# Head of a two-layer graph network on one core: normalisation factors on GpSimd, first convolutions in succession, another order of VectorE in the second iteration

## The chip, the core and the metric

The kernel runs on one core of a Trainium2 chip. The metric is the device time of one execution in microseconds, and the time of a kernel is the median of its runs. The core has five instruction queues that matter here: TensorE (PE in the rows; PEld is its weight load), VectorE (DVE), ScalarE (ACT), GpSimd (POOL) and SyncE (SP), which issues most DMA transfers. Each works through its own list in the written order. An instruction that needs another engine's result waits on a semaphore, and everything behind it on its own engine waits with it.

## The reference, cut to what matters

```python
# x: (32, 256, 128), adj: (32, 256, 256), all fp32
h  = relu(bn1(conv1d(xc, conv1_w, 0)))            # xc = x transposed, 1 tap
h  = bn2(conv1d(h, conv2_w, 8))                   # 17 taps
x_conv = relu(h + xc)
s  = x @ w_se.T + b_se
A  = exp(-(sq[:, :, None] + sq[:, None, :] - 2 s s^T)) * adj
msg = relu(x @ w_msg.T + b_msg);  x_nmp = A @ msg
gi = concat(x_conv, x_nmp) @ w_ih.T + b_ih;  gh = x @ w_hh.T + b_hh
r, z = sigmoid(gi_r + gh_r), sigmoid(gi_z + gh_z)
n  = tanh(gi_n + r * gh_n)
x  = layernorm(x + (1 - z) * n + z * x)
h  = (1 + eps) * x + adj @ x
x  = layernorm(x + relu(h @ W1 + b1) @ W2 + b2)
# bn(h, g, b, m, v): scale = g / sqrt(v + EPS); h * scale + (b - m * scale)
```

## The kernel before, in words

The 32 graphs are worked on as 16 pairs (PAIRS), 512 columns each, and the 17-tap convolution in 8 quads of two pairs. Nearly every product is done with three matmuls, since each fp32 operand is split in two parts, "hi" (a rounded copy, made by ScalarE) and "lo" (the rest, a subtraction on VectorE): x_hi and x_lo, w_hi and w_lo, v_hi and v_lo, xc and xn for the gates. Only the neighbour product of the first two pairs, the adjacency product and the messages use plain fp32 matmuls. The order on every engine is written out by hand.

**The head.** PE turns the weights and the first x pairs, through PSUM. `turn_x(k)` turns pair k, `copy_x(k)` on ScalarE writes x_hi and xT, `split_x(k)` on VectorE x_lo, `first_conv(k)` on PE is the 1-tap convolution, and `first_conv_out(k)` on ScalarE writes its normalised result to `hs`. That needs `bn_scale` and `bn_shift`, five small steps from the loaded vectors. Before, both normalisations are worked out together, four steps on VectorE and the power on GpSimd, once all eleven vectors (`vecs`) have landed. The 17-tap weights become 38 blocks in eleven "waves": `turn_wave` or `mix_wave` on PE, `copy_wave` on ScalarE (w_hi), `split_wave` on VectorE (w_lo).

**The 17-tap convolution of quad q** is evaluated at seven points. `v_unit_first`, `v_differences`, `v_unit_last` and `v_other` on VectorE build `v_t` from `hs`. `v_first` and `v_second` split it. PE runs `point_minus(q, a)` and `point_plus(q, a)`, 15 matmuls each. `copy_minus`, `conv_pair` and `conv_sum` add the results into `yc`. `conv_first` and `conv_second` make xc_hi and xc_lo for `conv_gates`.

**Iteration i of the main loop** (15 of them) finishes pair i's gates and, from i = 1, the second layer of pair i-1. For pair i: `turn_lr` and `copy_rows` (the state's factors), `distances` on PE, `exponential` on ScalarE, `mask` on VectorE (times adjT, which `turn_adj` has transposed), `neighbours` on PE, and the gates. `new_gate`, ScalarE's tanh, a subtraction on GpSimd and `state_out` on VectorE give the state yT. For pair i-1: `turn_y` on PE, `ln1_tiles` and `join_halves` on VectorE, two steps on GpSimd, `ln1_apply` on ScalarE, `aggregate` on PE. `message_second(k)` makes the lo part of the messages of pair k, for pairs 2 to 14.

## Time and profile before

| | |
|---|---|
| median of 3 runs | 406.45 us (405.03 to 408.05) |
| profiled execution, own time | 406.03 us |
| its span, first to last instruction | 404.1 us |
| mean granted TensorE clock | 0.994 |
| busy: PE, DVE, ACT, POOL | 383.2, 355.2, 271.4, 184.7 us |

The busy times are taken within the span. The time of an execution is 1.9 us more than its span, for what lies around it. A PE row's duration is that of the matmul from start to modelled end, so consecutive rows overlap; the distance from start to start is what one costs in a stream.

### The profile page before, as it was taken

The numbers are of one execution on the slowest core, as the hardware profiler recorded it, in microseconds if no ns is written. First come the engines' busy times: TensorE is split into PE (matmuls) and PEld (weight loads), VectorE is DVE, ScalarE is ACT, GpSimd is POOL, SyncE is SP. The second block draws the span as 40 slices with busy tenths as digits, with TensorE's granted clock in tenths as the row PEclk, the third lists the DMA queues.
The fourth block names the chain that finished last, engine by engine and source line by source line (L and its number), as shares of the span: only waits on it lengthen the run. The fifth ranks groups of instructions, "written<-read, shape, count | busy, mean of one in ns | idle before, by whom it ended". The sixth has DMA issues, their size and how long they took to land.

```text
span 404.1 us, 7105 instructions
## 1 busy us (share of the span) xinstructions
PE 383.2 (95%) x2354; PEld 336.6 (83%) x2354; DVE 355.2 (88%) x752; ACT 271.4 (67%) x540; POOL 184.7 (46%) x349
## 2 busy tenths in 40 slices
PE   7999987999999999999999999999999999999984
PEld 6889875888889988888889988888889987888753
DVE  6799886899988998899988998899988997796795
ACT  2566465577686777767686777767686776757253
POOL 4142024263554818273554817273554827271624
PEclk9999998999999999999999999999999999999999
DMA  8922112040303013030303012302002020000001
GB/s 230 213 40 44 37 28 52 0 80 27 80 26 65 16 43 64 28 79 28 79 28 67 18 40 61 81 0 66 14 26 54 17 64 2 26 2 26 0 28 52
DMA packets 66442, 19.47 MB, mean 48 GB/s; under 512 B 59700, under 2 KB 66247, under 8 KB 66279
## 3 DMA queue, kind: packets, MB, share of 16 engines
q1 hardware_dynamic: 66110, 17.77, 19.1%
q10 hardware_dynamic: 168, 1.12, 0.8%
q0 software_dynamic: 128, 0.13, 0.4%
q8 instruction: 19, 0.31, 0.3%
q14 instruction: 17, 0.13, 0.1%
HBM read 14.82 MB, written 4.19 MB: 47 GB/s over the span
## 4 chain that ended last, share of the span: by engine, by line
DVE 42%; PE 36%; issue 11%; ACT 7%; POOL 4%; DVEq 0%; ACTq 0%; POOLq 0%
PE ps L1634 7%; PE ps L1426 6%; PE ps L1428 6%; PE ps L1427 6%; DVE yc L1067 4%; DVE st L1148 3%; DVE st L1154 2%; POOL rstd L578 2%; DVE yT L1141 2%; DVE r_t L1139 2%; DVE g L1016 2%; DVE r_t L1131 2%; DVE r_t L1134 2%; DVE amask L1110 2%; ACT x L799 2%
## 5 line engine op out<-in xcount | busy, mean ns | idle before, releaser
L1426 PE MATMUL ps<-v_hi,w_hi 128*128 128x256 f32 x272 | 81.1, 298 | 1.9 <-DVE v_lo L1039 1.9
L1427 PE MATMUL ps<-v_lo,w_hi 128*128 128x256 f32 x272 | 77.6, 285 | 0.0
L1428 PE MATMUL ps<-v_hi,w_lo 128*128 128x256 f32 x272 | 77.4, 285 | 0.0
L618 POOL TENSOR_TENSOR r_t<-xT,r_t 128x512 f32<-128x512 f32 x15 | 19.2, 1278 | 96.9 <-ACT r_t L776 96.9
L1426 PEld LDWEIGHTS ps<-v_hi,w_hi 128*128 128x128 f32 x272 | 51.3, 189 | 5.4 <-DVE v_lo L1039 2.1
L1427 PEld LDWEIGHTS ps<-v_lo,w_hi 128*128 128x128 f32 x272 | 51.4, 189 | 0.4
L1428 PEld LDWEIGHTS ps<-v_hi,w_lo 128*128 128x128 f32 x272 | 51.4, 189 | 0.0
L585 POOL TENSOR_TENSOR late<-x,b_row 128x512 f32<-128x512 f32 x14 | 18.1, 1294 | 39.5 <-DVE v_t L1005 39.5
L578 POOL TENSOR_TENSOR rstd<-var,minus_half 128x4 f32<-128x4 f32 x29 | 33.8, 1167 | 0.0
L1634 PE MATMUL ps<-adjT,x 128*128 128x256 f32 x128 | 31.0, 385 | 3.0 <-ACT x L799 2.1
L1067 DVE SCALAR_TENSOR_TENSOR yc<-m_pm,ls,yc 128x512 f32<-128x512 f32 x48 | 33.8, 747 | 0.0
L591 POOL TENSOR_TENSOR adjT<-adjT,diag 128x512 f32<-128x512 f32 x16 | 20.3, 1268 | 29.0 <-DVE yT L1141 28.9
L1704 PE MATMUL ps<-gin,hidden 128*128 128x128 f32 x256 | 31.4, 275 | 0.4 <-ACT hidden L817 0.4
L1704 PEld LDWEIGHTS ps<-gin,hidden 128*128 128x128 f32 x256 | 30.0, 192 | 0.8 <-ACT hidden L817 0.6
L1634 PEld LDWEIGHTS ps<-adjT,x 128*128 128x128 f32 x128 | 23.4, 191 | 8.5 <-ACT x L799 4.7
L799 ACT ACTIVATE x<-ps,shift,rstd 128x128 f32<-128x128 f32 x56 | 21.1, 457 | 8.8 <-POOL shift L580 8.5
L825 ACT ACTIVATE late<-late,shift,rstd 128x128 f32<-128x128 f32 x60 | 24.6, 485 | 2.2 <-POOL shift L580 2.2
L727 ACT ACTIVATE ps<-ps 128x1024 f32<-128x1024 f32 x16 | 16.1, 1008 | 14.6 <-PE ps L1598 14.6
L744 ACT ACTIVATE v_hi<-v_t 128x552 fp32r<-128x552 f32 (+1 forms) x32 | 19.5, 609 | 7.1 <-DVE v_t L1005 7.0
L1039 DVE TENSOR_TENSOR v_lo<-v_t,v_hi 128x552 fp32r<-128x552 f32 (+1 forms) x32 | 21.1, 660 | 1.8 <-ACT v_hi L744 1.1
L1426 PE MATMUL ps<-x_hi,w_hi 128*128 128x512 f32 x48 | 20.5, 426 | 0.0
L1102 DVE STREAM_TRANSPOSE adjT<-adj_sq 128x1024 f32<-128x1024 f32 x16 | 19.8, 1237 | 0.0
(221 smaller groups left out, 1155.5 us busy)
## 6 DMA issues: line engine op xcount, KB each, us to landing
adj_sq<-in_adj_dram SPq DMA_DIRECT2D x64, 128.0 KB, 2.8
out_dram<-late SPq DMA_DIRECT2D x15, 256.0 KB, 2.1
x_in<-in_x_dram SPq DMA_DIRECT2D x48, 64.0 KB, 2.4
late<-in_L_gnn_conv_w_dram ACTq DMA_DIRECT2D x1, 1088.0 KB, 5.4
x_in<-in_x_dram SPq DMA_DIRECT2D x4, 256.0 KB, 6.0
ih_nat<-in_L_gnn_w_ih_dram SPq DMA_DIRECT2D x1, 384.0 KB, 4.1
gin<-in_L_gnn_W_dram SPq DMA_DIRECT2D x2, 128.0 KB, 3.7
out_dram<-late SPq DMA_DIRECT2D x2, 128.0 KB, 2.0
```

The costliest lines, as they stand in the source:

```text
L578: pool.tensor_tensor(rstd[:, slots], var[:, slots], minus_half[:, slots], ALU.pow).then_inc(ln_rstd, 1)
L591: pool.tensor_tensor(at, at, diag[:].unsqueeze(1).unsqueeze(1).to_broadcast([P, 2, BP, P]), ALU.add)\
L799: ins = act.activation(x1[:, t, :], ps[:, bank, t * P:(t + 1) * P], ACT.Identity, bias=shift[:, t:t + 1], scale=rstd[:, t:t + 1])
L825: ins = act.activation(out_tile(i)[:, t, :], y2[:, t, :], ACT.Identity, bias=shift[:, TILES + t:TILES + t + 1], scale=rstd[:, TILES + t:TI ...
L1039: dve.tensor_tensor(v_lo[:, vs, :], v_t[:, vs, :], v_hi[:, vs, :].bitcast(F32), ALU.subtract)\
L1067: ins = dve.scalar_tensor_tensor(sums(q, p1), pm, ls[:, p1, a:a + 1], sums(q, p1), ALU.mult, ALU.add)
L1102: dve.transpose(adjT[i % 2][:].rearrange("c t (g n) -> c t g n", n=SQ), adj_sq[i % 2][:].rearrange("n (g c t) -> n t g c", c=SQ, t=2)).the ...
L1426: pe.matmul(dst, w_hi[:, block_, :], moving_hi, start=start, stop=False)
L1427: pe.matmul(dst, w_hi[:, block_, :], moving_lo, start=False, stop=False)
L1428: return pe.matmul(dst, w_lo[:, block_, :], moving_hi, start=False, stop=stop)
L1634: ins = pe.matmul(ps[:, bank, k * N:(k + 1) * N].rearrange("c (p n) -> c p n", p=2), stationary[:, 2 * k + t, :], columns, start=(t == 0), ...
L1704: ins = pe.matmul(ps[:, bank, t * P:(t + 1) * P], hidden[:, h, t * P:(t + 1) * P], gin2[:, h, :], start=(h == 0 and not added), stop=(h == 1),
```

## The change

It touches the head and the first two iterations. The vectors of the first normalisation have a tile of their own (`bn1_vecs`), are turned by themselves, and `fold_norm` on GpSimd works out one normalisation after the other, five dependent small steps each; VectorE does none of them. The other small set-up steps (`b_rz`, `eps1`, `b_rs`, `b_zs`, `diag`) go to GpSimd too. PE runs `first_conv(0)` and `first_conv(1)` one behind the other, with the weights' turns behind them; ScalarE and VectorE follow that order. `point_minus(0, 0)` stands ahead of `messages(0)`, and `mix_wave(4)` ahead of `turn_lr(0)`.

In iteration 0, PE does `messages(2)` ahead of `conv_gates(0)`; VectorE does `v_unit_first(1)` ahead of `conv_second(0)`, the split of the next quad ahead of `new_gate(0)`, and leaves `v_differences(1)` to iteration 1. `turn_adj(1)` goes from iteration 1 to the end of iteration 0, where `message_second(2)` stood, which goes to iteration 1. There VectorE does `split_x(4)` ahead of the layer norm's sums and the mask right behind them; PE does `distances(1)` ahead of `turn_y(1)`. From iteration 2 on nothing is changed.

```diff
+        bn1_vecs = sb("bn1_vecs", [BN2, P])
+        vecs = sb("vecs", [VECS - BN2, P])
...
-            pool.wait_ge(bn_var, 1)
-            pool.tensor_tensor(bn_r[:], bn_t[:], minus_half[:, 0:2], ALU.pow).then_inc(bn_rsqrt, 1)
-            pool.wait_ge(bn_ready, 1)
+            def fold_norm(n, at):
+
+                k = slice(n - 1, n)
+                pool.tensor_scalar(bn_t[:, k], cols[:, at:at + 1], BN_EPS, 0.0, ALU.add, ALU.add).then_inc(bn_var, 1)
+                pool.wait_ge(bn_var, n)
+                pool.tensor_tensor(bn_r[:, k], bn_t[:, k], minus_half[:, 0:1], ALU.pow).then_inc(bn_rsqrt, 1)
+                pool.wait_ge(bn_rsqrt, n)
+                pool.tensor_tensor(bn_scale[:, k], cols[:, at + 1:at + 2], bn_r[:, k], ALU.mult).then_inc(bn_scaled, 1)
+                pool.wait_ge(bn_scaled, n)
+                pool.tensor_tensor(bn_t[:, k], cols[:, at + 3:at + 4], bn_scale[:, k], ALU.mult).then_inc(bn_mean, 1)
+                pool.wait_ge(bn_mean, n)
+                pool.tensor_tensor(bn_shift[:, k], cols[:, at + 2:at + 3], bn_t[:, k], ALU.subtract)\
+                    .then_inc(bn_ready, 1)
+
+            pool.wait_ge(bn1_cols_ready, 1)
+            fold_norm(1, BN1)
+            pool.wait_ge(cols_ready, 1)
+
+            pool.wait_ge(v_ready, 1)
+            fold_norm(2, BN2)
+            pool.wait_ge(bn_ready, 2)
...
+            pool.tensor_tensor(b_rz[:], cols[:, BIH:BIH + 2], cols[:, BHH:BHH + 2], ALU.add)
+            pool.tensor_scalar(eps1[:], eps_col[:], 1.0, 0.0, ALU.add, ALU.add).then_inc(bias_summed, 1)
+            pool.wait_ge(bias_summed, 1)
+            pool.tensor_scalar(b_rs[:], b_rz[:, 0:1], 0.5, 0.0, ALU.mult, ALU.add)
+            pool.tensor_scalar(b_zs[:], b_rz[:, 1:2], -0.5, 0.0, ALU.mult, ALU.add).then_inc(setup_done, 1)
+            pool.tensor_tensor(diag[:], ident[:], eps1[:].to_broadcast([P, P]), ALU.mult).then_inc(eps_ready, 1)
...
+            def whole_x(k):
+                if k < AT_ONCE:
+
+                    act.wait_ge(x_ready, k + 1)
+                act.activation(xT[k % T_RING][:], ps[:, turn_bank(k), :], ACT.Copy).then_inc(xT_ready, 1)
...
-            copy_x(0)
-            act.wait_ge(vecs_turned, 1)
-            act.activation(cols[:], ps[:, CV, 0:VECS], ACT.Copy).then_inc(cols_ready, 1)
-            copy_wave(0)
-            copy_x(1)
+            round_x(0)
+            act.wait_ge(bn1_turned, 1)
+            act.activation(cols[:, BN1:BN2], ps[:, CV, 0:BN2], ACT.Copy).then_inc(bn1_cols_ready, 1)
+            round_x(1)
+            whole_x(0)
             act.wait_ge(bn_ready, 1)
             act.wait_ge(pads_ready, 1)
             first_conv_out(0)
+            first_conv_out(1)
+            copy_wave(0)
             copy_wave(1)
             act.wait_ge(msgse_turned, 1)
             act.activation(msgse[:, 0:P + 3], ps[:, GZ, 0:P + 3], ACT.Copy).then_inc(msgse_ready, 1)
-            first_conv_out(1)
+            act.activation(cols[:, BN2:VECS], ps[:, GZ, SW:SW + VECS - BN2], ACT.Copy).then_inc(cols_ready, 1)
+            v_first(0, 0)
             copy_wave(2)
-            v_first(0, 0)
+            whole_x(1)
             copy_wave(3)
+            shift_x(0)
+            shift_x(1)
+            v_first(0, 1)
             relu_msg(0)
             copy_x(2)
-            v_first(0, 1)
             copy_minus(0, 0)
+            copy_wave(4)
             copy_rows(0)
-            shift_x(0)
-            shift_x(1)
-            copy_wave(4)
             first_conv_out(2)
             v_first(0, 2)
             copy_minus(0, 1)
+            copy_wave(5)
             relu_msg(1)
-            copy_wave(5)
             shift_x(2)
...
+                if i == 0:
+                    v_first(1, 0)
                 reset_gate(i)
-                if even and q + 1 < QUADS:
+                if even and i >= 1 and q + 1 < QUADS:
...
+            split_x(0)
             dve.wait_ge(tap_terms, 1)
             dve.tensor_tensor(u_unit[0], parts_unit[0], parts_unit[1], ALU.subtract).then_inc(u_ready, 1)
-            split_x(0)
-            dve.wait_ge(cols_ready, 1)
-            bn = cols[:, 0:8].rearrange("c (n k) -> c n k", n=2)
-            dve.tensor_scalar(bn_t[:], bn[:, :, 0], BN_EPS, None, ALU.add).then_inc(bn_var, 1)
+            split_x(1)
             dve.tensor_tensor(u_unit[1], parts_unit[0], parts_unit[1], ALU.add).then_inc(u_ready, 1)
-            dve.wait_ge(bn_rsqrt, 1)
-            dve.tensor_tensor(bn_scale[:], bn[:, :, 1], bn_r[:], ALU.mult).then_inc(bn_scaled, 1)
-            dve.wait_ge(bn_scaled, 1)
-            dve.tensor_tensor(bn_t[:], bn[:, :, 3], bn_scale[:], ALU.mult).then_inc(bn_mean, 1)
-            dve.wait_ge(bn_mean, 1)
-            dve.tensor_tensor(bn_shift[:], bn[:, :, 2], bn_t[:], ALU.subtract).then_inc(bn_ready, 1)
-            split_x(1)
+            v_unit_first(0)
+            v_unit_last(0)
             split_wave(0)
             split_wave(1)
-            v_unit_first(0)
-            v_unit_last(0)
+            v_second(0, 0)
             split_wave(2)
-            v_second(0, 0)
             v_differences(0)
+            v_other(0, 1)
             message_out(0)
-            v_other(0, 1)
             split_wave(3)
...
-            dve.tensor_tensor(b_rz[:], cols[:, BIH:BIH + 2], cols[:, BHH:BHH + 2], ALU.add)
...
+                if i == 1:
+
+                    split_x(head(i))
                 if i >= 1:
                     ins = ln1_tiles(i)
                     join_halves(i, ln_slots(i), ins)
+                if i == 1:
+                    conv_pair(1, 0)
+                    mask(i)
+                    message_second(2)
+                if i == 1:
+                    v_differences(1)
                 if i == 0:
                     split_wave(6)
                     conv_pair(0, 1)
                     split_wave(7)
-                if i < 2:
+                if i == 0:
                     turn_adj(i)
-                if head(i) is not None:
+                if i != 1 and head(i) is not None:
                     split_x(head(i))
                 if even and i >= 1:
                     conv_pair(q, 1)
-                elif ahead is not None:
+                elif i > 1 and ahead is not None:
                     conv_pair(ahead, 0)
-                mask(i)
+                if i != 1:
+                    mask(i)
                 if even:
...
-                    conv_second(i)
                     if i == 0:
                         v_unit_first(1)
+                    conv_second(i)
+                    if i >= 1 and q + 1 < QUADS:
+                        v_differences(q + 1)
                     if q + 1 < QUADS:
-                        v_differences(q + 1)
                         v_unit_last(q + 1)
...
+                if i == 0:
+                    v_second(1, 0)
...
+                if i == 0:
+
+                    turn_adj(1)
+                if i >= 1 and message(i) is not None and in_parts(message(i)):
                     message_second(message(i))
...
-            pe.wait_ge(vecs_loaded, 16 * 11)
-            pe.transpose(ps[:, CV, 0:VECS], vecs[:], ident[0:VECS, 0:VECS]).then_inc(vecs_turned, 1)
-            pe.wait_ge(u_ready, 1)
-            turn_wave(0)
+            pe.wait_ge(bn1_loaded, 16 * 4)
+            pe.transpose(ps[:, CV, 0:BN2], bn1_vecs[:], ident[0:BN2, 0:BN2]).then_inc(bn1_turned, 1)
             turn_x(1)
             pe.wait_ge(conv1_split, 1)
             first_conv(0)
-            pe.wait_ge(cols_ready, 1)
+            first_conv(1)
+            pe.wait_ge(u_ready, 1)
+            turn_wave(0)
+            pe.wait_ge(bn1_cols_ready, 1)
             turn_wave(1)
             pe.wait_ge(msg_loaded, 16 * 2)
             pe.transpose(ps[:, GZ, 0:P], msg_nat[:], ident[:])
-            pe.transpose(ps[:, GZ, P:P + 3], se_nat[:], ident[0:3, 0:3]).then_inc(msgse_turned, 1)
+            pe.transpose(ps[:, GZ, P:P + 3], se_nat[:], ident[0:3, 0:3])
+            pe.wait_ge(vecs_loaded, 16 * 7)
+            pe.transpose(ps[:, GZ, SW:SW + VECS - BN2], vecs[:], ident[0:VECS - BN2, 0:VECS - BN2])\
+                .then_inc(msgse_turned, 1)
             pe.wait_ge(u_ready, 2)
             turn_wave(2)
-            first_conv(1)
             pe.wait_ge(mix_ready, 1)
+            pe.wait_ge(xT_ready, 1)
             mix_wave(3, (0, 1))
+            point_minus(0, 0)
             messages(0)
-            point_minus(0, 0)
             turn_x(2)
             point_plus(0, 0)
+            pe.wait_ge(cols_ready, 1)
+            mix_wave(4, (2, 3))
             turn_lr(0)
-            pe.wait_ge(msgse_ready, 1)
-            mix_wave(4, (2, 3))
             first_conv(2)
...
+                if i == 0:
+
+                    messages(message(i))
                 conv_gates(i)
-                if message(i) is not None:
+                if i >= 1 and message(i) is not None:
```

How the instructions stand on VectorE at the head, from the subtraction of conv1's weights on. `hidden<-adjT` are the tap sums for weight waves 0 and 2, `x_lo` is `split_x`, `ev` and `v_t` are `v_unit_first` and `v_unit_last`. Before:

```order
L1199 TENSOR_TENSOR hidden<-adjT 128x512
L986 TENSOR_TENSOR x_lo<-ps,x_hi 128x512
L1203 TENSOR_SCALAR bn_t<-cols 128x2
L1204 TENSOR_TENSOR hidden<-adjT 128x512
L1206 TENSOR_TENSOR bn_scale<-cols,bn_r 128x2
L1208 TENSOR_TENSOR bn_t<-cols,bn_scale 128x2
L1210 TENSOR_TENSOR bn_shift<-cols,bn_t 128x2
L986 TENSOR_TENSOR x_lo<-ps,x_hi 128x512
L992 TENSOR_TENSOR w_lo<-ps,w_hi 128x512
L992 TENSOR_TENSOR w_lo<-ps,w_hi 128x128
L1010 SCALAR_TENSOR_TENSOR ev<-hs 128x552
```

After:

```order
L1034 TENSOR_TENSOR x_lo<-ps,x_hi 128x512
L1248 TENSOR_TENSOR hidden<-adjT 128x512
L1034 TENSOR_TENSOR x_lo<-ps,x_hi 128x512
L1250 TENSOR_TENSOR hidden<-adjT 128x512
L1058 SCALAR_TENSOR_TENSOR ev<-hs 128x552
L1061 TENSOR_TENSOR ev<-ev,hs 128x552
L1051 SCALAR_TENSOR_TENSOR v_t<-ev 128x276
L1053 SCALAR_TENSOR_TENSOR v_t<-ev 128x276
L1040 TENSOR_TENSOR w_lo<-ps,w_hi 128x512
```

The four normalisation steps are gone from VectorE, the second `x_lo` has come ahead of the second tap sum, and the two weight splits stand behind `v_t`.

VectorE again, from `conv_second(0)` (`xc_lo`) to the end of iteration 0. `g<-hs` is `v_differences(1)`, `v_lo` the split of the next quad, `r_t` with `ghn` and `ps` is `new_gate(0)`, `msg_pre` is `message_out(2)`. Before:

```order
L1080 SCALAR_TENSOR_TENSOR xc_lo<-yc,xc_hi 128x512
L1010 SCALAR_TENSOR_TENSOR ev<-hs 128x552
L1013 TENSOR_TENSOR ev<-ev,hs 128x552
L1016 TENSOR_TENSOR g<-hs 128x1108
L1003 SCALAR_TENSOR_TENSOR v_t<-ev 128x276
L1005 SCALAR_TENSOR_TENSOR v_t<-ev 128x276
L1131 SCALAR_TENSOR_TENSOR r_t<-r_t,ghn 128x512
L1134 SCALAR_TENSOR_TENSOR r_t<-r_t,ps 128x512
L1039 TENSOR_TENSOR v_lo<-v_t,v_hi 128x552
L1092 TENSOR_TENSOR msg_pre<-ps,msg_row 128x528
L976 STREAM_TRANSPOSE xT<-x_in 128x512
L1120 SCALAR_TENSOR_TENSOR msg_lo<-msg_pre,msg_hi 128x512
```

After:

```order
L1058 SCALAR_TENSOR_TENSOR ev<-hs 128x552
L1061 TENSOR_TENSOR ev<-ev,hs 128x552
L1128 SCALAR_TENSOR_TENSOR xc_lo<-yc,xc_hi 128x512
L1051 SCALAR_TENSOR_TENSOR v_t<-ev 128x276
L1053 SCALAR_TENSOR_TENSOR v_t<-ev 128x276
L1087 TENSOR_TENSOR v_lo<-v_t,v_hi 128x552
L1179 SCALAR_TENSOR_TENSOR r_t<-r_t,ghn 128x512
L1182 SCALAR_TENSOR_TENSOR r_t<-r_t,ps 128x512
L1140 TENSOR_TENSOR msg_pre<-ps,msg_row 128x528
L1021 STREAM_TRANSPOSE xT<-x_in 128x512
L1150 STREAM_TRANSPOSE adjT<-adj_sq 128x1024
```

Two `ev` steps now stand ahead of `xc_lo`, `g` is gone from between them and `v_t`, `v_lo` stands ahead of `new_gate`, and the adjacency's transpose has taken the place of `msg_lo`.

VectorE in iteration 1, from the last step of the layer norm's sums to the first step of `v_other(1, 1)`. `m_pm` is `conv_pair`. Before:

```order
L1168 SCALAR_TENSOR_TENSOR var<-sq,var 128x4
L1102 STREAM_TRANSPOSE adjT<-adj_sq 128x1024
L986 TENSOR_TENSOR x_lo<-xT,x_hi 128x512
L1054 SCALAR_TENSOR_TENSOR m_pm<-m_minus,ps 128x4x64
L1055 SCALAR_TENSOR_TENSOR m_pm<-ps,m_minus 128x4x64
L1110 TENSOR_TENSOR amask<-ps,adjT 128x1024
L1023 SCALAR_TENSOR_TENSOR ev<-g 128x552
```

After:

```order
L1216 SCALAR_TENSOR_TENSOR var<-sq,var 128x4
L1102 SCALAR_TENSOR_TENSOR m_pm<-m_minus,ps 128x4x64
L1103 SCALAR_TENSOR_TENSOR m_pm<-ps,m_minus 128x4x64
L1158 TENSOR_TENSOR amask<-ps,adjT 128x1024
L1168 SCALAR_TENSOR_TENSOR msg_lo<-msg_pre,msg_hi 128x512
L1064 TENSOR_TENSOR g<-hs 128x1108
L1071 SCALAR_TENSOR_TENSOR ev<-g 128x552
```

The transpose and `x_lo` no longer stand ahead of `amask`; `msg_lo` and `g` now stand behind it, ahead of `ev`.

## Rows read from the trace of the kernel before

**Rows 1.** The page: TensorE's busy time, then 40 slices of busy tenths and clock.

```profile
PE 383.2 (95%) x2354; PEld 336.6 (83%) x2354; DVE 355.2 (88%) x752; ACT 271.4 (67%) x540; POOL 184.7 (46%) x349
...
PE   7999987999999999999999999999999999999984
...
PEclk9999998999999999999999999999999999999999
```

**Rows 2.** Timeline of PE at the head: start, us, engine, line, operation, idle before.

```profile
9.13 0.75 PE L1499 MATMUL ps<-ident,hidden 128*128 128x128 f32 x4 [0.20 <-DVE hidden L1199]
...
12.32 0.50 PE L1544 MATMUL ps<-x_hi,conv_hi 128*128 128x512 f32 x1 [0.24 <-DVE x_lo L986]
...
17.42 1.14 PE L1562 MATMUL ps<-msgse,xT 128*128 128x132 f32 x8 [0.59 <-issue]
18.33 0.36 PE L1426 MATMUL ps<-v_hi,w_hi 128*128 128x256 f32 x1
...
23.46 0.44 PE L1581 MATMUL ps<-ident,lr 128*128 128x128 f32 x2 [0.78 <-POOL lr L568]
...
29.11 0.39 PE L1426 MATMUL ps<-v_hi,w_hi 128*128 128x256 f32 x1
```

**Rows 3.** The load of the second x pair, by tile: issue and landing.

```profile
L459 SPq DMA_DIRECT2D x_in<-in_x_dram x1: 404/404/404, 3.3 to 3.3; - x1
...
DMA to landing us min/median/max: 6.0/6.0/6.0
```

**Rows 4.** Timeline of ACT at the head.

```profile
10.42 0.59 ACT L669 ACTIVATE x_hi<-ps 128x512 fp32r<-128x512 f32 x1
...
13.32 1.03 ACT L681 ACTIVATE hs<-ps,bn_shift,bn_scale 128x256 f32<-128x256 f32 x2 [0.26 <-PE ps L1546]
...
23.94 0.76 ACT L719 ACTIVATE left<-ps 24x256 fp32r<-24x256 f32 x2 [1.15 <-PE ps L1581]
```

**Rows 5.** Timeline of DVE at the head.

```profile
9.81 0.68 DVE L1204 TENSOR_TENSOR hidden<-adjT 128x512 f32<-128x512 f32 x1
...
11.58 0.68 DVE L986 TENSOR_TENSOR x_lo<-ps,x_hi 128x512 fp32r<-128x512 f32 x1
...
22.55 0.80 DVE L1039 TENSOR_TENSOR v_lo<-v_t,v_hi 128x552 fp32r<-128x552 f32 x1 [0.40 <-ACT v_hi L744]
```

**Rows 6.** Timeline of POOL at the head.

```profile
10.06 1.02 POOL L536 TENSOR_TENSOR bn_r<-bn_t,minus_half 128x2 f32<-128x2 f32 x1 [4.33 <-DVE bn_t L1203]
...
21.59 0.20 POOL L556 TENSOR_TENSOR lr<-s_sq,lr 128x12 fp32r<-128x12 f32 x1
...
22.57 0.84 POOL L568 TENSOR_SCALAR lr<-lr 128x12 fp32r<-128x12 f32 x2
```

**Rows 7.** Timeline of PE, iterations 0 and 1.

```profile
42.20 1.89 PE L1634 MATMUL ps<-amask,hidden 128*128 128x256 f32 x8
...
49.27 0.50 PE L1426 MATMUL ps<-xc_hi,w_hi 128*128 128x512 f32 x1 [0.61 <-DVE xc_lo L1080]
...
54.65 0.39 PE L1426 MATMUL ps<-v_hi,w_hi 128*128 128x256 f32 x1 [1.90 <-DVE v_lo L1039]
...
62.48 0.50 PE L1544 MATMUL ps<-x_hi,conv_hi 128*128 128x512 f32 x1 [1.21 <-DVE x_lo L986]
...
64.33 3.62 PE L1634 MATMUL ps<-amask,hidden 128*128 128x256 f32 x8 [0.88 <-DVE amask L1110]
67.74 1.97 PE L1634 MATMUL ps<-adjT,x 128*128 128x256 f32 x8
```

**Rows 8.** Timeline of DVE, end of iteration 0 and iteration 1.

```profile
49.13 0.73 DVE L1010 SCALAR_TENSOR_TENSOR ev<-hs 128x552 f32<-128x552 f32 x1
...
50.54 1.30 DVE L1016 TENSOR_TENSOR g<-hs 128x1108 f32<-128x1108 f32 x1
...
60.61 1.25 DVE L1102 STREAM_TRANSPOSE adjT<-adj_sq 128x1024 f32<-128x1024 f32 x1
```

**Rows 9.** PE by stretches of one microsecond: us, busy (x), granted clock, DMA share, GB/s.

```profile
66.00:67.00 1.00, 1.00 (x4) 0.50 0.10 22
```

46 lines of the change are left out of this document (25 added, 21 removed).

## The prediction

> **What bounds the kernel now.** I read the page's busy shares first, then PE's timeline where its tenths fall. PE is busy 95% of the span [rows 1], and from slice 8 on nearly always 9, at full clock. So from iteration 2 on the kernel goes by PE's work; what the change can win lies where PE waits before that. In the 40 slices of 10.1 us the low ones are slice 1, slice 6, and slice 7, which is also the only one with a lower clock tenth. Next I read PE's idle times there. At the head it idles 0.20, 0.24, 0.59 and 0.78 us at the marked rows [rows 2], besides some 0.7 us ahead of the first of them. In iterations 0 and 1 it idles 0.61, 1.90, 1.21 and 0.88 us, each time behind a row of VectorE [rows 7]. Last I read the clock. The neighbour product of pair 0 takes 1.89 us and the same eight matmuls of pair 1 take 3.62 us [rows 7], because the granted clock there is 0.50 [rows 9], the lower level of 1.2 GHz. It fell behind the idles of 1.21 and 0.88 us with 0.8 us of work between them. So iterations 0 and 1 hold 4.6 us of waits and 1.7 us of slow clock.
>
> **The head.** The second x pair lands at 3.33 + 6.0 = 9.33 us [rows 3]. Before, its turn stood behind weight wave 0, and ScalarE read it at 10.42 [rows 4]. Wave 0 costs 0.59 us, the distance from 9.13 to the turn at 9.72. Now the turn goes at 9.38 and ends 0.70 later, as before, so x_hi is written from 10.1, x_lo from 10.7 (0.68 us, as in [rows 5]), and `first_conv(1)` starts at 11.45 against 12.32 [rows 2]. Its output goes to `hs` at 12.45 against 13.32 [rows 4], and VectorE's `v_unit_first`, which waits for it, starts at 13.5 and not behind 13.32 + 1.03 = 14.35. That is 0.85 us, if `bn_shift` is there in time.
>
> `bn_shift` now comes from five dependent steps on GpSimd: four small ones at 0.20 and a power at 1.02 [rows 6], with 0.06 us between them, some 2.1 us. Their vectors land between the conv1 weights (about 7.1) and the last of the eleven (8.6), so the chain starts between 8.8 and 9.3 and ends between 10.9 and 11.4. ScalarE needs it at 11.1 for the first output and is free again ahead of 12.45. On that reckoning the chain costs nothing; what covers it is the wait for `first_conv(1)`.
>
> The row of the trace that speaks against it: `lr<-lr` on GpSimd, twice, takes 0.84 us at 22.57, while such a step takes 0.20 at 21.59. It ends when the `v_lo` at 22.55 ends [rows 5, 6], a subtraction of two SBUF tensors. The tap sum `hidden<-adjT` is such an instruction too (0.68 us [rows 5]), and it now stands twice beside the chain, at 9.3 and at 11.4. If the late start meets the first, the chain is pushed 0.7 us and then meets the second, and `bn_shift` comes at 12.3. Then `hs` of pair 1 is written at 13.3, as before, and the 0.85 us are gone. The Trainium skill (GPSIMD Engine Reference, Specifications) says that GpSimd's SBUF interfaces are shared with VectorE and contended by VectorE instructions with two SBUF inputs. The row agrees, and by that rule the sum would be about 0.5 us smaller.
>
> Of the 0.85 us, PE keeps less. From `first_conv(1)` to the end of `mix_wave(3)` PE worked 17.42 - 0.59 - 12.32 = 4.5 us. Now waves 0, 1 and 2 and the small turns stand behind `first_conv(1)`, twelve transposes at 0.15 each from the row at 9.13. So PE comes to `point_minus(0, 0)` at 11.45 + 4.5 + 1.7 = 17.6, against 18.33, and `v_lo` is ready at 17.5. `messages(0)` (0.91 us, from 17.42 to 18.33) now stands behind it, so `point_plus(0, 0)` ends where it did, near 22.6. There the wait of 0.78 for `lr` goes, since `mix_wave(4)` stands first. What is late next is `copy_rows(0)`. `mix_wave(4)` ends at 26.4, its copy on ScalarE stands ahead of the rows (0.5 us in a stream), and the rows take 1.54 us (23.94 to 25.48 [rows 4]), so they are ready at 28.5. `point_minus(0, 1)` starts there against 29.11 [rows 2]: **0.6 us**, or none if GpSimd is held. The 0.62 us of small steps that leave VectorE at 33.0 stay hidden behind this order; GpSimd is idle there until the messages of pair 1. The second normalisation ends at 18 to 19.4 and is needed by ScalarE's `yc` at 18.4 and by `ls` at 30; it can push `v_first(0, 1)` by nothing, because that waits for `v_t` until 20.9.
>
> **Iterations 0 and 1.** I follow the chain with the old durations. The sums of the convolution end 0.6 us earlier, at 47.2. Now the two `ev` steps (49.13 to 50.54, 1.41 us [rows 8]) come ahead of xc_lo, which ends at 49.25, not at 48.6. So `conv_gates(0)` starts at 49.3, as before [rows 7]; the 0.6 us are spent. But `messages(2)` (0.90 us) already stands in that gap, so PE is through at 51.5 and not at 52.4.
>
> VectorE goes on with `v_t` (0.8 us), without `g` (1.3 us [rows 8]) ahead of it and with `v_lo` ahead of `new_gate`. ScalarE's v_hi ends at 50.7 and v_lo at 51.45. PE starts `point_minus(1, 0)` at 51.65 against 54.65 [rows 7]: 3.0 us. What is late next is the state. `new_gate` runs from 51.4, the tanh from 52.9, GpSimd's subtraction to 55.0, and VectorE does `turn_adj(1)` (1.25 us [rows 8]) meanwhile, to 55.3. yT is ready at 56.7, against 58.0. PE waits 0.2 us for the rows of `distances(1)` (55.6) and 0.5 for `turn_y` (56.7). The `x_gates` and `first_conv(4)` follow to 59.3, the latter no longer behind x_lo, which is split ahead of the sums.
>
> The mask is the point of the sum. Before, the sums, 1.25 us of transpose and 0.6 of x_lo stood ahead of it [rows 8], and it ended just ahead of `neighbours(1)` at 64.33 [rows 7]. Now: sums from 57.35 to 58.9, `conv_pair` to 59.5, mask to 60.75. `neighbours(1)` starts at 60.85 against 64.33: **3.5 us**, with PE idle for 1.4 us ahead of it.
>
> **The clock.** In the 3.4 us ahead of that product PE had waits of 2.1 us before; now it has 1.4 to 1.5. At 52.7 it idled 1.90 us in one stretch and kept its clock in the work that followed [rows 7]. I take it that the clock stays at 2.4 GHz; the product then costs 1.72 us to its successor instead of 3.41 (64.33 to 67.74): **1.7 us**. The bounds are 0 and 1.7, since the trace shows one stretch at either level.
>
> **What comes new.** `msg_lo` (0.7) and `g` (1.3) now stand between the mask and `v_other(1, 1)`, so v_t of `point_minus(1, 1)` is ready at 64.2, and ScalarE's v_hi, xn_hi and ghn follow it to 65.9. PE, through with `aggregate(1)` and the reset gate at 65.05, waits **0.9 us**. Before, all of that had ended while PE was on the slow product.
>
> **The sum.** 3.5 + 1.7 - 0.9 = 4.3 us at `point_minus(1, 1)`, which holds the head's 0.6 as far as it survives (with the head at the old time the same walk gives 3.1 + 1.7 - 1.0 = 3.8). Behind it the order is the old one, VectorE has 1.5 us of idle ahead of the next `new_gate` and had as much before, and PE's tenths are 9 to the end [rows 1]: the shift is kept. 406.03 - 4.3 = 401.7 for the profiled execution, which lay 0.4 us under the median, so **402.2 us** for the median, 1.0% faster. About 1% (4.1 us) is what a measurement of this kernel can tell from no change, and the forecast lies on that line.
>
> **Rivals.**
> - *GpSimd is held by the tap sums*: 3.8 us, 402.7. For it the row of 0.84 us; against it that an early landing of four small vectors slips the chain past both.
> - *The clock still falls in iteration 1, or at the head*, where PE now idles some 0.7 us twice within 3.5 us: 4.3 - 1.7 = 2.6 us, 403.9. Against it the kept clock around 52.7.
> - *The waits of 0.9 and 1.4 us are shorter than I walk them* (ScalarE finishing ghn earlier, VectorE a little ahead): up to 5.3 us, 401.1.
> - *Part of it is given back later*, VectorE being busy for 88% and so next in line: 1 to 2.5 us left, 404 to 405.5. Against it the idle of VectorE in each iteration.
> - *Slower: the GpSimd chain starves the head.* If every one of its five steps is held as the row of 0.84 us is or worse, 1.3 us a step, `bn_shift` comes at 15.8 and not at 11.4. Both outputs to `hs` stand behind it, PE finishes the weight turns and idles 3 us, and the clock goes to its lower level in the point products, 1.7 us more. That takes 3.5 + 1.7 of which iterations 0 and 1 give 3.8 back: 408 us. It decides from about 1.1 us a step; against it, only two tap sums stand on VectorE in that time.
>
> **How the numbers follow.** Chances: the forecast (401.5 to 402.9) 0.50; held GpSimd 0.15; clock 0.11; shorter waits 0.09; given back 0.09; slower than before 0.06. The range 400.8 to 404.6 takes in the first four with the spread of the medians shown, and leaves out 0.15 to 0.2. Faster by over 1% (under 402.4) holds a little over half of the first case, the third of the second that spread brings down, and the shorter waits: 0.46. Slower by over 1% is the part of the last case in which the clock falls too: 0.04. The rest is 0.50.
>
> **What would show it.** In the changed trace: `first_conv(1)` near 11.45 and `ev<-hs` near 13.5; the five GpSimd steps in about 2.1 us; no idle of 1.90 ahead of `point_minus(1, 0)`, which starts near 51.6; `neighbours(1)` near 60.9 and 1.9 us long at a clock of 1.00; a new idle of about 0.9 ahead of `point_minus(1, 1)`; from there each row 4.3 us earlier than before. A product of 3.6 us, a chain of over 3 us, or a shift that shrinks from iteration 2 on would each make the forecast wrong.

## The result, and the profile after

| | before | changed |
|---|---|---|
| median, same chip (12 executions each) | 406.52 us | 404.10 us |
| lowest and highest | 404.79 to 408.13 | 403.19 to 405.07 |
| profiled execution: time, span | 406.03, 404.1 | 403.19, 401.1 |

The ratio is 0.9948, with a 95% interval of 0.9928 to 0.9968. That is 0.5% faster, 2.4 us, where 4.3 were forecast; the time lies in the range. The profiled executions differ by 2.84 us (3.0 in the span). The changed kernel's profile is of its lowest time, 0.9 us under its median; the profile before lies 0.5 us under its own.

The page after, against [rows 1]. Counted from 1, slices 6 and 7 are a digit higher each, slice 2 and the last but one are a digit lower, and the 8 in the clock row's slice 7 is gone.

```profile
PE 381.1 (95%) x2355; PEld 335.0 (84%) x2355; DVE 354.4 (88%) x743; ACT 270.9 (68%) x541; POOL 192.3 (48%) x363
...
PE   7899998999999999999999999999999999999884
...
PEclk9999999999999999999999999999999999999998
```

The timeline of TensorE at the head, against [rows 2], and of GpSimd's new chain, against [rows 6]:

```profile
8.97 0.66 PE L1567 MATMUL ps<-ident,x_in 128*128 128x128 f32 x4 [0.69 <-DMA x_in<-in_x_dram]
...
11.04 0.50 PE L1591 MATMUL ps<-x_hi,conv_hi 128*128 128x512 f32 x1 [0.71 <-DVE x_lo L1034]
...
28.70 0.36 PE L1473 MATMUL ps<-v_hi,w_hi 128*128 128x256 f32 x1 [0.39 <-ACT right L759]
```

```profile
8.68 0.24 POOL L542 TENSOR_SCALAR bn_t<-cols 128x1 f32<-128x1 f32 x1 [2.91 <-ACT cols L880]
9.00 0.58 POOL L544 TENSOR_TENSOR bn_r<-bn_t,minus_half 128x1 f32<-128x1 f32 x1
...
10.21 0.19 POOL L550 TENSOR_TENSOR bn_shift<-cols,bn_t 128x1 f32<-128x1 f32 x1
```

The chain takes 1.7 us (8.68 to 10.40) and costs nothing. `point_minus(0, 1)` starts 0.4 us earlier (28.70 against 29.11), and `distances(0)` 0.45 (33.53 against 33.98). TensorE now waits for the landing of the second x pair itself.

TensorE in iterations 0 and 1, against [rows 7]:

```profile
49.57 0.50 PE L1473 MATMUL ps<-xc_hi,w_hi 128*128 128x512 f32 x1 [0.33 <-DVE xc_lo L1128]
...
51.90 0.37 PE L1473 MATMUL ps<-v_hi,w_hi 128*128 128x256 f32 x1
...
61.15 1.97 PE L1681 MATMUL ps<-amask,hidden 128*128 128x256 f32 x8 [1.56 <-DVE amask L1158]
...
66.49 0.36 PE L1473 MATMUL ps<-v_hi,w_hi 128*128 128x256 f32 x1 [0.95 <-ACT ghn L805]
```

The idle of 1.90 us is gone. The product starts 3.18 us earlier and takes 1.97 instead of 3.62 us, at a granted clock of 1.00. The new wait is there, 0.95 us. `point_minus(1, 1)` starts 3.75 us earlier. From there the two traces run side by side, 3.68 to 3.70 apart in `distances(2)` to `distances(6)`. Two steps take it back, 0.34 us around 182 and 0.35 us in the tail:

```profile
131.20 0.61 POOL L577 TENSOR_TENSOR lr<-msg_pre,lr 128x12 fp32r<-128x12 f32 x1
...
135.22 1.29 POOL L607 TENSOR_TENSOR late<-x,b_row 128x512 f32<-128x512 f32 x1
...
176.53 2.74 POOL L577 TENSOR_TENSOR lr<-msg_pre,lr 128x12 fp32r<-128x12 f32 x1
...
181.04 1.28 POOL L607 TENSOR_TENSOR late<-x,b_row 128x512 f32<-128x512 f32 x1
```

```profile
136.48 1.40 DVE L1115 SCALAR_TENSOR_TENSOR yc<-m_pm,ls,yc 128x512 f32<-128x512 f32 x2
...
181.81 1.72 DVE L1115 SCALAR_TENSOR_TENSOR yc<-m_pm,ls,yc 128x512 f32<-128x512 f32 x2
...
369.49 0.69 DVE L1182 SCALAR_TENSOR_TENSOR r_t<-r_t,ps 128x512 f32<-128x512 f32 x1 [0.46 <-DVE r_t L1179]
```

The same place of the program stands at 131 to 137 and, two iterations on, at 176 to 182. A small GpSimd step once takes 0.61 us and once 2.74. In the first case the wide addition behind it ends at 136.51, just as VectorE's sum starts. In the second it still has 0.51 us to go when the sum starts (181.04 + 1.28 - 181.81), and the sum takes 1.72 us and not 1.40. The last row is the tail's. Before, the same step had no idle ahead of it:

```profile
372.52 0.69 DVE L1134 SCALAR_TENSOR_TENSOR r_t<-r_t,ps 128x512 f32<-128x512 f32 x1
```

### The profile page after: what moved, and what is told of

Same layout as the page of the kernel before. It is cut to its first block, busy times and chain, and to the rows that moved or that the text cites. A ratio compares the mean times of both kernels' runs of the same rounds, so it can differ in the third digit from the quotient of the medians.

```text
span 401.1 us, 7115 instructions
## 1 busy us (share of the span) xinstructions
PE 381.1 (95%) x2355; PEld 335.0 (84%) x2355; DVE 354.4 (88%) x743; ACT 270.9 (68%) x541; POOL 192.3 (48%) x363
## 4 chain that ended last, share of the span: by engine, by line
DVE 43%; PE 33%; issue 11%; ACT 7%; POOL 3%; DMA 1%; SPq 1%; DVEq 0%; ACTq 0%
PE ps L1473 6%; PE ps L1475 6%; PE ps L1474 6%; PE ps L1681 5%; DVE yc L1115 4%; DVE st L1196 3%; DVE yT L1189 2%; DVE r_t L1187 2%; DVE st L1202 2%; POOL rstd L600 2%; DVE g L1064 2%; DVE r_t L1179 2%; DVE r_t L1182 2%; DVE amask L1158 2%; ACT x L839 2%
## 5 line engine op out<-in xcount | busy, mean ns | idle before, releaser
L865 ACT ACTIVATE late<-late,shift,rstd 128x128 f32<-128x128 f32 x60 | 24.6, 484 | 2.2 <-POOL shift L602 2.2
```

Of the source, the lines that this page charges most:

```text
L865: ins = act.activation(out_tile(i)[:, t, :], y2[:, t, :], ACT.Identity, bias=shift[:, TILES + t:TILES + t + 1], scale=rstd[:, TILES + t:TI ...
```

## Experiments: the clock

**The kernel before, once more.**

> The kernel before, unchanged, profiled once more: is its slow neighbour product there in every execution? Theory A (the clock falls in some executions only, and the spread of the times before, 405.0 to 408.1, comes from that): 1 in 2 that the neighbour product of pair 1 now takes 1.9 us and not 3.62, and then the span is 402.4 to 402.6. Rival (the fall is part of the kernel's timing and comes each time; the spread comes from elsewhere): 3.6 us again, at a granted clock of 0.50, span near 404.

407.56 us. Stretches of one microsecond. Behind the length stand the busy times of TensorE, its weight load, VectorE, ScalarE and GpSimd, then the granted clock, the DMA share and GB/s:

```profile
57.00:58.00 1.00, 1.00 (x7) 1.00 (x6) 0.96 (x2) 0.63 (x2) 0.00 (x0) 0.50 0.42 67
67.00:68.00 1.00, 1.00 (x4) 0.82 (x3) 0.29 (x1) 0.66 (x1) 0.00 (x0) 0.50 0.48 109
```

That falls vary from one execution to the next is right. The theory gave this one an even chance of no fall and the rival expected one; there were two. The clock fell behind the idle of 1.90 us at 54.72, where the first profile had kept it, and again in the neighbour product, which took 3.59 us. 93 more executions of the kernel before were timed with their mean clock, beside the kernels below. In 27 it is 0.997 or more (median span 402.8), in 42 it is 0.991 to 0.996 (404.4), and in 24 it is 0.990 or less (406.4). So a fall costs 1.6 to 2.0 us, and the profile that the forecast used shows the commonest case, one.

**TensorE's idle filled, at one place and at both.**

```diff
 first_conv(4), ahead of pe.wait_ge(x_ready, 5):
+for _ in range(4):
+    pe.matmul(ps[:, conv1_bank(4), :], conv1_hi[:], x_hi[1][:], start=True, stop=True)
 neighbours(1), ahead of the wait for the mask: three more, into GNI
 second kernel also: point_minus(1, 0), ahead of pe.wait_ge(v_split, 5)
+for _ in range(14):
+    pe.matmul(ps[:, CV, 0:HALF], conv1_hi[:], x_hi[1][:, 0:HALF], start=True, stop=True)
```

> The kernel before with seven extra matmuls of 128x512 on TensorE in iteration 1 that fill two of its idle times: four ahead of the wait for x_lo of first_conv(4) (0.94 of 1.21 us), three ahead of the wait for the mask (0.7 of 0.88 us). Their results are overwritten by the products that follow, so nothing else changes. If the slow product comes from TensorE's idle just ahead of it: neighbours(1) starts near 64.3 as before, takes 1.9 us at clock 1.00, and everything behind it is 1.7 us earlier: ratio 0.996 where the fall comes in every execution, 0.998 where it comes in half of them. Rival, that the clock falls for another reason (the 1.90 us idle at 52.7 some us before, or an instant of the chip's own): 3.6 us as before, ratio 1.000 or slightly above.

> The kernel before with extra matmuls in three idle times of TensorE: the seven of the kernel filled earlier, and fourteen of 128x256 ahead of point_minus(1, 0), where it idles 1.90 us (their results are overwritten). If every fall of the clock starts behind one of these idles: all runs at mean clock 0.998 or more, spans 402.4 to 403, median time 404.5, ratio 0.995 to 0.997, and no run above 405.5. That would show how much of the changed kernel's gain is the clock alone. Rival, that falls come from elsewhere in the kernel or from the chip: groups at 404.2 and 406.2 as before, ratio 0.999 to 1.001.

With the one place filled the product holds its clock at its old start:

```profile
64.42 1.97 PE L1639 MATMUL ps<-amask,hidden 128*128 128x256 f32 x8 [0.18 <-issue]
```

But the ratio is 1.0001 (0.9974 to 1.0027): 6 of 12 executions still have clocks of 0.987 to 0.995 and spans of 404.3 to 406.9. The last is more than one fall, and no trace of it was kept. With the idle ahead of `point_minus(1, 0)` filled too, all 12 spans lie between 402.5 and 403.1. Median 404.63 against 406.33, ratio 0.9958 (0.9938 to 0.9977). So it was TensorE's idle in these places that let the clock fall, and 1.7 us can be had from useless work alone. The changed kernel, timed beside it at 403.88, is 0.75 us better than that. Of what the change gives, some 0.75 us is thus not the clock, where the forecast had 4.3 - 1.7 = 2.6.

## Experiments: the parts of the change

**The head alone, and the iterations alone.** The diff cut in two: everything up to the loop, and the loop.

> The head of the changed kernel (order of the first convolutions, normalisation factors on GpSimd, all small steps there) with iterations 0 and 1 as before. By the forecast the head gives 0.6 us where point_minus(0, 1) starts, of which little reaches the end, since conv_gates(0) waits for VectorE: 0.0 to 0.6 us at the end, ratio 0.999 to 1.000, and the slow neighbour product stays (3.6 us). Rival, that the head is worth as much as it showed in the changed kernel and is carried on: distances(0) 0.45 us earlier and the end 0.45 earlier, ratio 0.999. A third, that GpSimd is held: no gain at distances(0).

> The head as before, iterations 0 and 1 as in the changed kernel. The forecast walked this case at 3.8 us at point_minus(1, 1) (3.1 for the earlier neighbour product, 1.7 for the clock, 1.0 back for the new wait). From the changed kernel's trace (3.75 with the head): 3.3 us there, neighbours(1) near 61.6 and 1.9 us long at full clock, and at the end 2.6 us in the profiled execution; as median 2.0 to 3.0 us faster, ratio 0.993 to 0.995. Rival, that the head's 0.45 us was needed for the clock to hold (idle ahead of it longer): a product of 3.6 us and only about 1.5 us left, ratio 0.996 to 0.997.

Head alone: 407.55 against 406.08, ratio 1.0033 (1.0004 to 1.0063). At equal clock it is as fast as before (spans 403.0 at 0.997, 404.3 to 404.8 at 0.993), but 6 of 12 executions show 0.989 or less against 5 of 25 before. The earlier head is spent at `conv_gates(0)` (49.04 against 49.27) and the two idles stay. The expectation of 0.0 to 0.6 us of gain is missed: the median is 1.5 us worse, by more falls of the clock. Iterations alone: 403.06, ratio 0.9937 (0.9915 to 0.9959), all clocks 0.996 or more.

**What the head is worth: both side by side.**

> The changed kernel beside the one without its head, on one chip. The head's gain follows the landing of the second x pair (turned at 8.85 to 9.86, distances(0) 24.6 behind that or 25.3 where the clock fell too); with the old head distances(0) starts at 33.9 to 34.2 whatever lands when. If that is all: the two kernels' medians within 0.3 us of each other, the changed one with the larger spread. Rival, that the changed head costs by itself: this kernel 0.5 to 1.0 us slower than the one without its head, as the two earlier calls seem to say (403.9 and 404.1 against 403.1).

> The head of before with the changed iterations 0 and 1, in one call with the changed kernel: 403.1 as before if the earlier figure holds. Rival, that the 403.1 was a matter of chip or chance (8 runs): 403.8 to 404.1, the same as the changed kernel.

403.38 (402.73 to 405.76) with the changed head, 403.19 (402.64 to 403.94) with the old one. The first theory holds. In nine profiles with the changed head the second x pair is turned between 8.84 and 9.86 us. Seven times `distances(0)` follows 24.5 to 24.6 us behind that (33.40 to 34.19). Twice it follows 25.3 us behind it (34.96 and 35.15), and there the clock fell. TensorE in an execution with 34.96, and its stretch with the columns as above:

```profile
9.62 0.66 PE L1567 MATMUL ps<-ident,x_in 128*128 128x128 f32 x4 [1.37 <-DMA x_in<-in_x_dram]
...
11.69 0.80 PE L1591 MATMUL ps<-x_hi,conv_hi 128*128 128x512 f32 x1 [0.71 <-DVE x_lo L1034]
```

```profile
12.00:13.00 1.00, 1.00 (x3) 0.74 (x3) 0.24 (x1) 0.33 (x1) 0.00 (x0) 0.50 0.85 191
```

The mean of the nine is 34.05. The ten profiles with the old head have 33.91 to 34.18, mean 34.03. At `distances(0)` the head is worth nothing in the mean, and the profile after had one of its best. It also carries a risk: of 34 executions of the changed kernel three have a mean clock of 0.993 or less, of 26 with the old head and the changed iterations none.

**Iteration 0's part and iteration 1's part alone.** The loop's diff cut in two: the edits that bring `point_minus(1, 0)` forward (`messages(2)`, `v_unit_first(1)`, `v_first(1, 0)`, `v_second(1, 0)`, and `g` left to iteration 1), and those that bring the mask forward.

> The kernel before with iteration 0's part of the change alone: messages(2) ahead of conv_gates(0), ev for the next quadruple ahead of xc_lo, v_hi ahead of the reset gate and v_lo ahead of new_gate; g of the second quadruple stands behind the mask of iteration 1. The order ahead of that mask is the old one (transpose of the adjacency and x_lo ahead of it). If the idle of 1.90 us is worth itself only as far as the state comes earlier: point_minus(1, 0) near 52.3, yT 1.0 to 1.5 us earlier, neighbours(1) near 63.1 (1.2 us of 64.33), the waits of first_conv(4) and neighbours(1) still there, and falls of the clock in iteration 1 in part of the runs. Time 404.5 to 405.5, ratio 0.996 to 0.998. Rival, that this part carries most of the 3.2 us: neighbours(1) at 62 or earlier, ratio 0.995 or less.

> The kernel before with iteration 1's part alone: turn_adj(1) already in iteration 0, x_lo of the next pair ahead of the layer's sums, the mask straight behind them, distances(1) ahead of the turned state on TensorE. The idle of 1.90 us ahead of point_minus(1, 0) stays. Expected: point_minus(1, 0) at 54.7, neighbours(1) near 62.5 (1.8 us of 64.33); of the two places where the clock fell the second is gone and the first stays, so runs in two groups 1.7 us apart. Time 404 to 405.5, ratio 0.995 to 0.998. Rival, that both parts are needed together, since the mask waits for the state: neighbours(1) at 63.5 or later.

Iteration 0's part: 404.58, ratio 0.9941 (0.9919 to 0.9963), better than the 0.996 to 0.998 expected. `point_minus(1, 0)` starts at 52.27, `neighbours(1)` at 63.54 (expected 63.1). The clock still falls in most executions, but hardly costs: seven spans at 0.993 are 402.6 to 403.9, where the kernel before has 404.4, it seems because the slow stretch now lies where TensorE waits anyway (granted clock 0.50 from 60 to 62 us in the profile, with TensorE busy for 0.55 us of the second). Iteration 1's part: 404.96, ratio 0.9952 (0.9923 to 0.9981), in its profile:

```profile
54.77 0.39 PE L1437 MATMUL ps<-v_hi,w_hi 128*128 128x256 f32 x1 [1.90 <-DVE v_lo L1039]
63.57 1.97 PE L1645 MATMUL ps<-amask,hidden 128*128 128x256 f32 x8 [1.53 <-DVE amask L1110]
```

Each alone brings the product forward by 0.8 us, with both it is 2.7 (61.67 with the old head). The second expectation was 1.1 us too good, and its rival is right: the mask's order pays in full only once the state is early. The two groups came there: clocks of 0.996 to 0.999 with spans of 401.5 to 402.3, and 0.993 or less with 403.0 to 404.8. Their medians lie 1.4 us apart, not 1.7.

## Experiments: what was given back

**The changed kernel again; ghn early; the wide addition late.**

```diff
 ScalarE, iteration 1
 ln1_apply(i)
+gate_hidden(1)                # was behind xn_first(1)
 VectorE, iteration 1: message_second(2) behind v_second(1, 1), was ahead of g
 the other kernel: GpSimd, ahead of add_b2(i) in even iterations
+pool.wait_ge(conv_added, q + 1)
```

> The changed kernel once more, beside the two edits of it below. Theory (from the runs so far): the kernel before runs in steps of 1.6 to 1.8 us by how often its clock falls (spans 402.6, 404.2 and 406.2 at mean clocks 0.999, 0.994 and 0.989), the changed one hardly at all; so its runs spread over less, 401 to 403 as span, at clocks above 0.995, and the median difference is 2 to 3 us, ratio 0.993 to 0.995. Rival, that the changed kernel has its own falls in part of its runs: spans with a second group 1.7 us up at clocks of 0.994 or less.

> The changed kernel with two steps of iteration 1 moved: ScalarE writes ghn right behind the normalised x (ahead of hs, v_hi and xn_hi), and VectorE's msg_lo stands behind v_lo of point_minus(1, 1) and not ahead of g. If the idle of 0.95 us ahead of point_minus(1, 1) is the price of that order: it shrinks to 0.1 us or less, everything behind starts 0.8 to 0.9 us earlier, ratio to the kernel before 0.002 lower than the changed kernel's in the same call. Rival, that another step waits in its place (xn_lo for the message gates, or x for gin_hidden): 0 to 0.4 us.

> The changed kernel with GpSimd's wide addition (late<-x,b_row, 1.3 us) in even iterations held back behind the last sum of the convolution. In the changed kernel's trace one such addition started at 181.04 and the sum yc<-m_pm,ls,yc beside it took 1.72 us and not 1.40, which moved everything behind by 0.34 us; in the kernel with the iterations alone this came four times (sums of 1.73, 1.89, 1.89, 2.06). If this meeting is what spreads the changed kernel's runs: all sums 1.40 to 1.42, no step of 0.3 to 0.65 us anywhere, median 0.4 to 1.0 us lower than the changed kernel's in the same call, and the runs within 0.5 us. Rival, that the long sums come from the small steps of lr on GpSimd: sums of 1.7 or more still there, no change.

Again: 403.88, ratio 0.9939 (0.9913 to 0.9964), spans of 400.6 to 403.2 and no second group 1.7 us up. Its profile has sums of 1.89, 1.89 and 1.88 us in three of the six iterations 2, 4, ... 12; the execution shown at the head above has three of 1.89. Each moves what follows by 0.45 us. The four profiles of the kernel before and its filled versions have none. Twelve profiles of kernels with parts of the change and GpSimd's old order have 15 in all, from none (five of them) to four. From iteration 2 on it is the same code; it seems to have the meeting or to miss it by the phase in which it comes. In all 15 a small GpSimd step of 2.74 to 2.84 us stands ahead of the addition.

The losses fit a hold of the sum until the addition ends. With 0.51 us of the addition left when it starts it takes 0.32 us longer, with 0.67 left (the sums of 1.89) 0.49, with 0.84 left 0.66. The loss is what was left less 0.18 us, and with 0.20 us or less left it is nothing. `h_lo` and `xn_lo`, which have one input in PSUM, stand beside the addition each time (135.28 and 135.88 in the trace above) and keep their 0.68 us.

ghn early: 402.77, ratio 0.9917 (0.9890 to 0.9944), 1.1 us under the changed kernel. The wait is gone, and no other took its place. That is more than the wait's 0.95; its profile also has no long sum.

Addition late: no sum above 1.42 us in the profile, so the meeting was the cause of the long sums. But the median is 404.86, 1.0 us worse, where 0.4 to 1.0 better was expected. The addition now lies beside `xc_lo` in each even iteration, which takes 0.91 us where the changed kernel's took 0.65, and two iterations take 45.60 us and not 45.33.

```profile
140.41 1.30 POOL L607 TENSOR_TENSOR late<-x,b_row 128x512 f32<-128x512 f32 x1 [2.73 <-issue]
```

```profile
141.35 0.91 DVE L1130 SCALAR_TENSOR_TENSOR xc_lo<-yc,xc_hi 128x512 fp32r<-128x512 f32 x1
```

**The addition first, and the best version.** In the even iterations:

```diff
-build_lr(i + 1)
 add_b2(i)
+build_lr(i + 1)
```

> The changed kernel with ghn early, and in even iterations GpSimd's wide addition ahead of the small steps of lr and not behind them, so that a late lr can't push it beside the sum yc<-m_pm,ls,yc. If the meeting of the two is the loss: sums of 1.40 to 1.42 throughout, additions starting within 0.1 us of the same place in each even iteration, no cost elsewhere, runs within 0.8 us, median 402.3 or less. Rival, as in the kernel with the addition held back: the small steps, now later, meet other instructions and each even iteration costs 0.2 us, 403.5 or more.

> The head of the kernel before, the changed iterations 0 and 1, and ghn and msg_lo moved as in the kernel with ghn early. The changed head turned out to start when the second x pair lands (distances(0) 24.6 us behind that landing, in three executions), the old one not. If the changed head is worth nothing in the mean, this kernel is as fast as the one with both, 402.8 within 0.5 us. Rival, that the head's 0.45 us of one execution is the rule: 0.4 us slower, 403.2.

> The best version so far (old head, changed iterations 0 and 1, ghn early: 401.9), with GpSimd's wide addition ahead of lr's small steps in the even iterations 2 to 12. In the kernel that had this order in iteration 14 too, every sum took 1.40 to 1.43 but the one of that iteration, 2.46, beside an addition at 355.12. Without it there: no sum above 1.43, the last third 1.0 us faster than that kernel's, median 401.4 to 401.9 and runs within 0.8 us. Rival, that the old order was not hit often enough to cost anything: no difference to 401.9.

Addition first: 403.13 (402.58 to 403.83), ratio 0.9893 (0.9860 to 0.9926), no better than ghn early alone in another set of runs. The sums up to iteration 12 take 1.40 to 1.43, but in iteration 14 the early addition meets another. It has 1.25 us left when the sum starts, and the sum takes 1.06 longer, as the losses above have it:

```profile
355.12 1.29 POOL L607 TENSOR_TENSOR late<-x,b_row 128x512 f32<-128x512 f32 x1 [0.38 <-ACT x L842]
```

```profile
355.16 2.46 DVE L1121 SCALAR_TENSOR_TENSOR yc<-m_pm,ls,yc 128x512 f32<-128x512 f32 x2
```

Old head with ghn early: 401.85 (401.39 to 402.51), ratio 0.9865 (0.9829 to 0.9900). It was expected at 402.8 within 0.5 us and is 0.4 us better than that allows, 0.9 under the same kernel with the changed head, which was measured in another set of runs. So the changed head may even cost; one cost of it, in the tail, comes next. The changed head with the addition first, timed beside it, is 1.3 us slower, of which the sum above can be 1.06. With the old head and the addition first up to iteration 12: 401.76 (401.61 to 401.96), ratio 0.9885 (0.9857 to 0.9914). The two kernels with the old head were not timed side by side. Their medians don't differ, so the last expectation's rival holds for the median, though the spread of this one's six executions is the least of all kernels. Timed beside it, the changed kernel is 1.6 us slower. TensorE in it; `point_minus(1, 1)` waits for nothing:

```profile
61.50 1.96 PE L1659 MATMUL ps<-amask,hidden 128*128 128x256 f32 x8 [1.56 <-DVE amask L1118]
...
65.84 0.39 PE L1451 MATMUL ps<-v_hi,w_hi 128*128 128x256 f32 x1
```

**The stall in the tail.** Nine, or four, copies of one column on VectorE in its idle at 4.1 to 6.3 us of the changed kernel.

```diff
+for k in range(9):   # 4 in the other
+    dve.tensor_scalar(pad[:, k:k + 1], ident[:, k:k + 1], 1.0, None, ALU.mult)
```

> The changed kernel with nine copies of one column added on VectorE in its first idle time (4.1 to 6.3 us), where they cost nothing: it then issues as many instructions ahead of iteration 0 as about the kernel before. All seven executions with the changed head show an idle of 0.46 us between two dependent steps of the last new gate on VectorE (r_t<-r_t,ps), all ten with the old head 0.1. If it depends on where in VectorE's instruction stream this step stands: the idle is gone here, and turn_y(last) stands 3.3 us behind distances(last) and not 3.6. Rival, that it comes from what the changed head does elsewhere (GpSimd, ScalarE): still 0.46.

> The same with four such copies. By the theory of the place in the stream the idle moves to another VectorE instruction in the tail, or goes; by the rival it stays at 0.46 ahead of r_t<-r_t,ps.

403.80 and 403.28 us (before 405.05), one execution each, so the times say nothing; the rows do. The idle is gone in both, and `turn_y(last)` follows `distances(last)` by 3.27 and 3.26 us, where the changed kernel's took 3.62. VectorE with four:

```profile
368.78 0.69 DVE L1180 SCALAR_TENSOR_TENSOR r_t<-r_t,ghn 128x512 f32<-128x512 f32 x1 [2.56 <-ACT r_t L811]
369.58 0.69 DVE L1183 SCALAR_TENSOR_TENSOR r_t<-r_t,ps 128x512 f32<-128x512 f32 x1
```

So the stall doesn't come from what the changed head does on GpSimd or ScalarE, which is still there. The reading that fits is that it goes by how many VectorE instructions stand ahead of it; the changed kernel has nine fewer in the whole program (743 against 752). One thing is left open: both edits also add the tile `pad`, which moves the tiles behind it, and no run has the tile without the copies. The Trainium skill (Runtime: NRT & Kernel Launch, Instruction fetch mechanics) says that an engine's instructions are fetched in blocks and that crossing into the next is mostly hidden. A dependence on the count would agree with that; that this stall is such a crossing no trace here shows. 0.35 us of it reaches the end.

## Why the prediction was wrong

The steps of the walk up to `point_minus(1, 1)` held in the trace, 0.55 us too large in all. The step that failed is the last one, "the shift is kept": 3.75 us at `point_minus(1, 1)` became 3.0 at the end, by one long sum (0.34) and the stall in the tail (0.35). With it fails the head's 0.6 us as a term of a median, where it is 0.0 in the mean of nine profiles. In medians the clock gives its 1.7 us, and what the new orders give besides is some 0.75 us, where 2.6 were forecast.

| term | forecast | changed trace | what the runs add |
|---|---|---|---|
| head, at `distances(0)` | 0.6 | 0.45 | 0.0 in the mean of nine profiles |
| `neighbours(1)` | 3.5 | 3.18 | 0.8 from either half alone |
| clock | 1.7 | 1.6 | 1.7 as median; mostly 0, 1 or 2 falls before |
| new wait | -0.9 | -0.95 | undone: 1.1 faster, in part by other things |
| at `point_minus(1, 1)` | 4.3 | 3.75 | |
| long sum | 0 | -0.34 | 3 of 6 sums in two more profiles, 1.4 us |
| tail stall | 0 | -0.35 | with the changed head in all seven profiles without added copies, with the old in none of ten |
| end | 4.3 | 3.0 | 2.4 as median |

- **The head.** The chain on GpSimd was walked at 2.1 us and took 1.7 (the power on one column takes 0.58, not the 1.02 of two columns). It wasn't held there, though the tap sum at 9.11 stood beside it, so the first rival failed. In one of the nine profiles its power was held, 1.16 us and not 0.58, and that cost nothing, as the x pair landed later still. What the forecast missed is that the change puts TensorE behind a transfer: it took the landing of 9.33 from one trace as fixed. It moves by 1.0 us from one execution to the next, and the old order hid that behind weight wave 0.
- **The neighbour product.** 3.18 against 3.5, of which 0.3 were lost at `conv_gates(0)`, which came at 49.57 and not 49.3. The waits were nearly as walked: 0.23 us for `turn_y` (0.5 forecast), none for `distances(1)` (0.2), 1.56 for the mask (1.4). The new wait ended at 66.49 and not 65.9, and that is the 0.55 us by which the walk was too large.
- **The clock.** The size was right for the profile and for the median, and that was luck: the forecast took one fall as a fixed part of the kernel, and one is the commonest of several cases. The kept clock behind the idle of 1.90 us was read as a rule ("kept its clock in the work that followed"), but it was one case of two. The rival of a fall at the head, held off by that row, occurs in two of nine profiles.
- **Kept to the end.** "The order is the old one" was true and not enough. Two things that no row of before showed depend on phase and on position: a meeting of GpSimd and VectorE, and a stall that goes when a few instructions (and a tile) are added. The prediction had seen that GpSimd and VectorE meet, in the row of 0.84 us, but only as a cost to GpSimd at the head; here GpSimd's addition holds VectorE. The rival "given back later" had this direction but the wrong carrier: it looked at VectorE's busy share. It had 1.8 us or more given back; the trace lost 0.7.

The changed trace ends 3.0 us early and the medians differ by 2.4. The rest is the luck of both traces: the changed one lies 0.9 us under its median, the one before 0.5 under its own. A landing at the mean would be 0.5 of the 0.9 and one more long sum 0.45; whether it is these is not shown. How often each kernel has a long sum beyond these profiles stays open, and so does what in the phase decides between 0.61 and 2.74 us on GpSimd.

## What to carry to other kernels

Before you cost a term from a profile, look at whether the shown times come in steps; here 405.0, 406.5 and 408.1 were, by the groups of the later executions, zero, one and two falls of the clock, and the profile was one draw. A step that moves up to a transfer's landing takes over that transfer's spread, and unneeded matmuls in TensorE's idle are a quick test of how much of a gain is clock. A shift is kept only while every engine keeps its phase: look for wide GpSimd instructions next to VectorE's long ones, on either side of the present place, and ask how much of the one is left when the other starts.
